# Cross-attention over 64 batches: in one slot of eight, the last chunk's store goes to SP as DMAs of 125 and 3 lines

## The chip, the cores and the metric

The kernel runs on one core of a Trainium2 chip. The metric is the device time of one execution in microseconds (us), lower is better; kernels are compared by the medians of their runs.

## The reference

For each of 64 batches, 512 rows of x (512 wide) attend to 77 rows of context (512 wide). The context rows are keys and values at once, and x is added to the result.

```python
# H_real = x: (64, 512, 512), H_fake = ctx_1024: (64, 77, 512), float32
scores = jnp.einsum('brd,bfd->brf', H_real, H_fake)
weights = jax.nn.softmax(scores, axis=-1)
context = jnp.einsum('brf,bfd->brd', weights, H_fake)
return H_real + context
```

## The kernel before

The host lays x and the context of a batch side by side, transposed, so that one batch is one block of 128 lines (partitions) of 2368 floats, 9472 bytes a line: x in four row tiles of four chunks of 128 columns each, then the context. One DMA of 128 lines brings a batch into `xc_sb`, of which there are eight, one a slot; batch b lives in slot b % 8 (`Batch.slot`), and `Batch.round` counts how often the slot has been used. The result of a batch stands in `out_sb` of the same slot, 128 lines of 2048 floats (8 KB), in four chunks of 512 floats (2 KB).

What happens to a batch: TensorE (PE) computes the scores (`score`, L267, 64 recorded matmuls), ScalarE (ACT) their exponentials with the row maxima that VectorE (DVE) has found (L358, L416), GpSimd (POOL) scales them (L224) and arranges the context (L209, L210), PE turns both (L277, L287), ACT and DVE split the turned tiles into a high and a low part (L323, L396), PE multiplies them (`attend`, L300, eight matmuls in four chunks), and DVE adds x to each chunk and writes it into `out_sb` (`add`, L391). Each addition raises `chunk_added` by one.

The engines run ahead of each other by hand-written steps: PE's step t turns the context of batch t-1, scores batch t, turns the weights of t-1 and attends for t-2. ACT's step t ends with `store` of batch t-2 (L348): it waits until `chunk_added` has all four chunks and issues one DMA of 128 lines of 8 KB. SP's stream is the loads: eight at the start (the first batch in five pieces, L162 and L165), then `reload` (L174 to L178), which waits until all four chunks of the batch eight before are added, since only then is the slot's x no longer needed, and issues the load of the next batch in this slot (L159). In the last two batches SP stores by chunk (L172). At its end SP waits for `stored` of every slot.

A DMA raises its semaphore by 16 in all when it has landed (`DMA = 16`). DVE's `add` of chunk 0 waits for `stored` of the slot (L389), so that it doesn't write over a result that is still being stored. What SP issues goes through DMA queue q1, what ACT issues through q10; q8 and q14 bring instructions.

Of the kernel before, what the change touches and what calls it, by code (L numbers as in the profile page):

```python
# [41 lines left out]
P = 128  # L42
UNROLL = 8
Q = 32
H = 64
DMA = 16
# [2 lines left out]
TILES = 4  # L49
CHUNKS = 4  # L50
LINE = 64


class Batch:
# [11 lines left out]
def cross_attention(nc, xcT, outT):  # L66
    B, _, W = xcT.shape
    K, T, C = KEYS, TILES, CHUNKS
    R = T * P
# [9 lines left out]
    with ExitStack() as stack:  # L79
# [57 lines left out]
        context_ready = semaphore("context_ready")  # L137
        chunk_added = semaphore("chunk_added")

        def tiles(bank):  # L140
            return bank[:, 0:T * K].rearrange("p (t k) -> p t k", t=T)

# [12 lines left out]
        @block.sync  # L155
        def _(sp):
            def load(b):
                if b.offset > 0:
                    sp.dma_start(xc_sb[b.slot][:], xcT[b.index]).then_inc(x_loaded[b.slot], DMA)  # L159
                    return  # L160

                sp.dma_start(xc_sb[0][:, T * R:W], xcT[0, :, T * R:W]).then_inc(first_ctx_loaded, DMA)  # L162
                for t in range(T):
                    rows = slice(t * R, t * R + R)
                    sp.dma_start(xc_sb[0][:, rows], xcT[0, :, rows]).then_inc(first_loaded[t] if t else x_loaded[0], DMA)  # L165

            def store_by_chunk(b):

                for c in range(C):
                    sp.wait_ge(chunk_added, b.index * C + c + 1)  # L170
                    part = slice(c * R, c * R + R)
                    sp.dma_start(outT[b.index, :, part], out_sb[b.slot][:, part]).then_inc(stored[b.slot], DMA)  # L172

            def reload(i, t):  # L174
                b = Batch(i, t)

                sp.wait_ge(chunk_added, (b.index - UNROLL) * C + C)
                load(b)  # L178

            for t in range(UNROLL):  # L180
                load(Batch(0, t))

            rounds = B // UNROLL - 1
            with sp.Fori(0, rounds) as i:
                for u in range(UNROLL):
                    reload(i, UNROLL + u)
            for t in range(UNROLL + rounds * UNROLL, B):
                reload(0, t)

            for t in range(B - 2, B):  # L190
                store_by_chunk(Batch(0, t))

            for s in range(UNROLL):
                by_chunk = s in ((B - 2) % UNROLL, (B - 1) % UNROLL)
                stores = len(range(s, B, UNROLL)) + (C - 1 if by_chunk else 0)
                sp.wait_ge(stored[s], stores * DMA)

        @block.gpsimd
# [120 lines left out]
        @block.scalar  # L319
        def _(act):  # L320
            def copy(out, in_):

                return nc.scalar.activation(out, in_, ACT.Copy)  # L323

            def high_ctx(b):
                stack0, stack1 = ctx[b.parity]
                act.wait_ge(ctx_turned, b.index + 1)
                if b.offset >= 2:

                    act.wait_ge(context_ready, b.index * C - C)  # L330
                copy(stack0[:], ctx_ps[:])
                copy(stack1[3 * Q:P, :], ctx_ps[0:Q, :]).then_inc(ctx_high_ready, 1)

            def high_probs(b):
                stack0, stack1 = pT[b.parity]
                act.wait_ge(probs_turned, b.index + 1)
                copy(stack1[0:3 * Q, :], pT_ps[0:3 * Q, :])

            def complete_probs(b):
                stack0, stack1 = pT[b.parity]  # L340

                copy(stack1[3 * Q:P, :], pT_ps[0:Q, :])
                copy(stack0[2 * Q:P, :], pT_ps[2 * Q:P, :]).then_inc(probs_high_ready, 1)

            def store(b):

                act.wait_ge(chunk_added, b.index * C + C)
                act.dma_start(outT[b.index], out_sb[b.slot][:]).then_inc(stored[b.slot], DMA)  # L348

            def exponentiate(b):  # L350

                act.wait_ge(neg_max_ready, b.index + 1)
                if b.offset >= 2:

                    act.wait_ge(probs_ready, b.index - 1)
                s = b.parity
                for r in range(T):
                    last = nc.scalar.activation(exps[s][:, r, :], tiles(scores[s])[:, r, :], ACT.Exp,  # L358
                                                bias=neg_max[s][:, r:r + 1], accum_out=row_sum[s][:, r:r + 1])
                last.then_inc(exps_ready, 1)  # L360

            def step(i, t):
                if t >= 1:
                    high_probs(Batch(i, t - 1))
                exponentiate(Batch(i, t))
                if t >= 1:
                    complete_probs(Batch(i, t - 1))
                high_ctx(Batch(i, t))
                if t >= 2:
                    store(Batch(i, t - 2))  # L370

            steps(act, step, end=B)
            high_probs(Batch(0, B - 1))
            complete_probs(Batch(0, B - 1))

        @block.vector
        def _(dve):

            nc.vector.memset(ones[:].bitcast(F32), 1.0).then_inc(ones_ready, 1)  # L379
            for s in range(2):  # L380
                for tile in (probs[s][:, :, K + Z:P], ctx_cols[s][:, :, K + Z:P], ctx[s][1][2 * Q:3 * Q, :].bitcast(F32)):
                    nc.vector.memset(tile, 0.0).then_inc(pads_zeroed, 1)

            def add(b, c):

                dve.wait_ge(context_ready, b.index * C + c + 1)
                if b.offset >= UNROLL and c == 0:

                    dve.wait_ge(stored[b.slot], b.round * DMA)  # L389
                out = out_sb[b.slot][:, c * R:c * R + R].rearrange("p (t r) -> p t r", t=T)  # L390
                nc.vector.tensor_tensor(out, context[c][:].rearrange("p (t r) -> p t r", t=T),  # L391
                                        x_sb[b.slot][:, :, c, :], ALU.add).then_inc(chunk_added, 1)

            def low(out, value, high):

                return nc.vector.tensor_tensor(out, value, high.bitcast(F32), ALU.subtract)  # L396

            def low_ctx(b):
                stack0, stack1 = ctx[b.parity]
                if b.offset >= 2:  # L400

                    dve.wait_ge(context_ready, b.index * C - C)
                dve.wait_ge(ctx_high_ready, b.index + 1)
                low(stack1[0:K, :], ctx_ps[0:K, :], stack0[0:K, :]).then_inc(ctx_low_ready, 1)

            def low_probs(b):
                stack0, stack1 = pT[b.parity]
                dve.wait_ge(probs_high_ready, b.index + 1)
                low(stack0[0:K, :], pT_ps[0:K, :], stack1[0:K, :]).then_inc(probs_low_ready, 1)

            def find_max(b):
                dve.wait_ge(scores_ready, b.index + 1)
                if b.offset >= 2:

                    dve.wait_ge(exps_ready, b.index - 1)
                nc.vector.tensor_reduce(neg_max[b.parity][:], tiles(scores[b.parity]), AX.X, ALU.max,  # L416
                                        negate=True).then_inc(neg_max_ready, 1)

            def invert_sum(b):
                dve.wait_ge(exps_ready, b.index + 1)  # L420
                if b.offset >= 2:

                    dve.wait_ge(probs_ready, b.index - 1)
                nc.vector.reciprocal(inv_sum[b.parity][:], row_sum[b.parity][:]).then_inc(inv_sum_ready, 1)  # L424

            def step(i, t):
                find_max(Batch(i, t))
                if t >= 1:
                    low_ctx(Batch(i, t - 1))

                if t >= 2:
                    for c in range(2):
                        add(Batch(i, t - 2), c)
                invert_sum(Batch(i, t))
                if t >= 2:
                    for c in range(2, C):
                        add(Batch(i, t - 2), c)
                if t >= 1:
                    low_probs(Batch(i, t - 1))

            steps(dve, step, peel=PEEL + UNROLL, rounds=ROUNDS - 1, end=B - 1)

            step(0, B - 1)
            low_ctx(Batch(0, B - 1))
            for c in range(2):
                add(Batch(0, B - 2), c)
            low_probs(Batch(0, B - 1))
            for c in range(2, C):
                add(Batch(0, B - 2), c)
            for c in range(C):  # L450
                add(Batch(0, B - 1), c)
# [29 lines left out]
```

## Time and profile before

| | |
|---|---|
| time, median of 3 runs | 360.42 us (360.3 to 360.69) |
| profiled execution: its own time | 360.58 us |
| profiled execution: span from first to last instruction | 358.7 us |
| TensorE's mean granted clock over the span | 0.996 |
| bytes read and written by the core | 77.59 MB and 67.11 MB |

The span leaves out what lies before the first and behind the last instruction, 1.9 us here. PE, DVE, ACT and POOL are the computing engines; the core has 16 DMA engines besides, over which each DMA is shared out. DMA shares are means over these 16, so that a share of 1.00 over 100 us is 1600 us of packets. The page cuts the span into 40 slices of 9 us each.

### The profile page before, as it was taken

The numbers are of one execution on the slowest core, as the hardware profiler recorded it, in microseconds if no ns is written. First come the engines' busy times: TensorE is split into PE (matmuls) and PEld (weight loads), VectorE is DVE, ScalarE is ACT, GpSimd is POOL, SyncE is SP. The second block draws the span as 40 slices with busy tenths as digits, with TensorE's granted clock in tenths as the row PEclk, the third lists the DMA queues.
The fourth block names the chain that finished last, engine by engine and source line by source line (L and its number), as shares of the span: only waits on it lengthen the run. The fifth ranks groups of instructions, "written<-read, shape, count | busy, mean of one in ns | idle before, by whom it ended". The sixth has DMA issues, their size and how long they took to land.

```text
span 358.7 us, 13808 instructions
## 1 busy us (share of the span) xinstructions
PE 340.2 (95%) x5132; PEld 294.3 (82%) x5132; DVE 277.4 (77%) x519; ACT 268.1 (75%) x833; POOL 116.9 (33%) x262
## 2 busy tenths in 40 slices
PE   8899999999999999999999999999999999999972
PEld 6788888888888888888888888887888878878851
DVE  1387888878888888888888888778777787787883
ACT  1787787778778877877787788777687787776860
POOL 1432443344234324433442343242332433423310
PEclk9999999999999999999999999999999999999998
DMA  7999999999999999999999999999999999998466
GB/s 249 430 412 426 422 427 422 423 424 425 429 427 425 427 426 425 426 432 426 427 425 425 428 429 426 425 426 428 426 429 425 427 427 424 428 430 348 164 274 214
DMA packets 19888, 144.93 MB, mean 404 GB/s; under 512 B 2208, under 2 KB 2336, under 8 KB 3872
## 3 DMA queue, kind: packets, MB, share of 16 engines
q1 hardware_dynamic: 10944, 79.70, 53.4%
q10 hardware_dynamic: 8928, 65.02, 43.1%
q8 instruction: 10, 0.16, 0.2%
q14 instruction: 6, 0.05, 0.0%
HBM read 77.59 MB, written 67.11 MB: 403 GB/s over the span
## 4 chain that ended last, share of the span: by engine, by line
PE 60%; DMA 30%; DVE 3%; ACT 3%; issue 2%; POOL 0%; DVEq 0%; ACTq 0%; SPq 0%; POOLq 0%
DMA xc_sb<-xcT 30%; PE scores L267 27%; PE context L300 19%; PE pT_ps L287 7%; PE ctx_ps L277 5%; DVE out_sb L391 2%; ACT exps L358 2%; PE context L249 2%; ACT pT L323 1%; DVE pT L396 0%; POOL probs L224 0%; DVE ctx L396 0%; DVEq L79 0%; ACTq L79 0%; DVE inv_sum L424 0%
## 5 line engine op out<-in xcount | busy, mean ns | idle before, releaser
L323 ACT ACTIVATE pT<-pT_ps 96x512 fp32r<-96x512 f32 (+2 forms) x192 | 113.5, 591 | 69.5 <-PE pT_ps L287 67.2
L391 DVE TENSOR_TENSOR out_sb<-context,xc_sb 128x512 f32<-128x512 f32 x256 | 164.3, 684 | 0.5
L267 PE MATMUL scores<-xc_sb 128*64 128x77 f32 x4096 | 152.6, 231 | 6.5 <-DMA xc_sb<-xcT 6.5
L267 PEld LDWEIGHTS scores<-xc_sb 128*64 128x64 f32 x4096 | 142.6, 136 | 19.3 <-DMA xc_sb<-xcT 11.9
L224 POOL TENSOR_TENSOR probs<-exps,inv_sum 128x308 f32<-128x308 f32 (+1 forms) x128 | 73.6, 598 | 226.3 <-DVE inv_sum L424 144.5
L300 PE MATMUL context<-pT,ctx 128*128 128x512 f32 x512 | 134.2, 404 | 0.8 <-issue 0.8
L300 PEld LDWEIGHTS context<-pT,ctx 128*128 128x128 f32 x512 | 91.4, 189 | 17.9 <-issue 1.2
L358 ACT ACTIVATE exps<-scores,neg_max 128x77 f32<-128x77 f32 x256 | 78.3, 317 | 8.1 <-DVE neg_max L416 8.1
L416 DVE TENSOR_REDUCE neg_max<-scores 128x4 f32<-128x308 f32 x64 | 30.6, 479 | 64.8 <-PE scores L267 64.8
L323 ACT ACTIVATE ctx<-ctx_ps 128x512 fp32r<-128x512 f32 (+1 forms) x128 | 75.7, 591 | 2.3
L358 ACT ACTIVATION_READ_ACCUMULATOR exps<-scores,neg_max 128x1 f32 x256 | 51.1, 200 | 0.0
L396 DVE TENSOR_TENSOR pT<-pT_ps,pT 77x512 fp32r<-77x512 f32 x64 | 43.3, 677 | 1.1 <-ACT pT L323 1.0
L287 PE MATMUL pT_ps<-identity,probs 128*128 128x128 f32 x256 | 41.9, 286 | 2.2 <-DVE pT L396 2.1
L396 DVE TENSOR_TENSOR ctx<-ctx_ps,ctx 77x512 fp32r<-77x512 f32 x64 | 43.3, 677 | 0.7 <-ACT ctx L323 0.6
L277 PEld LDWEIGHTS ctx_ps<-identity,ctx_cols 128*128 128x128 f32 x256 | 31.7, 140 | 9.2 <-POOL ctx_cols L210 0.8
L277 PE MATMUL ctx_ps<-identity,ctx_cols 128*128 128x128 f32 x256 | 38.6, 273 | 0.5 <-DVE ctx L396 0.5
L287 PEld LDWEIGHTS pT_ps<-identity,probs 128*128 128x128 f32 x256 | 26.7, 140 | 8.0 <-POOL probs L224 2.7
L209 POOL COPY ctx_cols<-xc_sb 128x308 f32<-128x308 f32 x64 | 28.6, 448 | 1.6 <-DMA xc_sb<-xcT 1.6
L210 POOL COPY ctx_cols<-xc_sb 128x180 f32<-128x180 f32 x64 | 21.9, 342 | 0.0
L424 DVE RECIPROCAL inv_sum<-row_sum 128x4 f32<-128x4 f32 x64 | 11.4, 178 | 7.2 <-ACT exps L358 2.9
L249 PE MATMUL context<-ones 128*128 128x512 f32 x12 | 5.5, 642 | 1.5 <-DVE ones L379 1.5
L249 PEld LDWEIGHTS context<-ones 128*128 128x128 f32 x12 | 3.8, 327 | 2.4 <-DVE ones L379 1.5
(11 smaller groups left out, 3.9 us busy)
## 6 DMA issues: line engine op xcount, KB each, us to landing
xc_sb<-xcT SPq DMA_DIRECT2D x63, 1184.0 KB, 21.4
outT<-out_sb ACTq DMA_DIRECT2D x62, 1024.0 KB, 18.5
outT<-out_sb SPq DMA_DIRECT2D x8, 256.0 KB, 3.0
xc_sb<-xcT SPq DMA_DIRECT2D x4, 256.0 KB, 4.2
xc_sb<-xcT SPq DMA_DIRECT2D x1, 160.0 KB, 2.3
```

The source lines that it names most:

```text
L209: nc.gpsimd.tensor_copy(cols[:, :, 0:K], source[:])
L210: nc.gpsimd.tensor_copy(cols[:, :, K:K + Z], source[:, :, Q:K]).then_inc(ctx_cols_ready, 1)
L224: last = nc.gpsimd.tensor_tensor(probs[b.parity][:, :, cols], source, scale.to_broadcast(list(source.shape)), ALU.mult)
L267: last = nc.tensor.matmul(tiles(scores[b.parity])[h, t, :], x_sb[b.slot][:, t, c, h], ctxT_sb[b.slot][:, c, :], start=(c == 0), stop=(c == ...
L277: last = nc.tensor.transpose(ctx_ps[:, c * P:(c + 1) * P], ctx_cols[b.parity][:, c, :], identity[:])
L287: last = nc.tensor.transpose(pT_ps[:, t * P:(t + 1) * P], probs[b.parity][:, t, :], identity[:])
L300: last = nc.tensor.matmul(context[c][:], ctx[b.parity][n][:, c * P:(c + 1) * P], pT[b.parity][n][:], start=(n == 0), stop=(n == 1))
L323: return nc.scalar.activation(out, in_, ACT.Copy)
L358: last = nc.scalar.activation(exps[s][:, r, :], tiles(scores[s])[:, r, :], ACT.Exp, bias=neg_max[s][:, r:r + 1], accum_out=row_sum[s][:, r ...
L391: nc.vector.tensor_tensor(out, context[c][:].rearrange("p (t r) -> p t r", t=T), x_sb[b.slot][:, :, c, :], ALU.add).then_inc(chunk_added, 1)
L396: return nc.vector.tensor_tensor(out, value, high.bitcast(F32), ALU.subtract)
L416: nc.vector.tensor_reduce(neg_max[b.parity][:], tiles(scores[b.parity]), AX.X, ALU.max, negate=True).then_inc(neg_max_ready, 1)
```

## The change

For slot 4 (`SPLIT`), ACT's `store` covers only the first three chunks of each line (1536 of 2048 floats). The fourth chunk is stored by SP in two DMAs, one of lines 0 to 124 (`BULK` = 128 // 5 * 5 = 125) and one of lines 125 to 127. SP issues them in `reload`, right behind the load into the same slot, for the batch eight before; the chunks have been waited for already. Batch 60, the last one in slot 4, gets them behind the last load, with a wait of its own. Slot 4 thus has three store DMAs a batch, which the counts of `stored` follow.

```diff
+SPLIT = 4
+FEW = 5
...
+        BULK = P // FEW * FEW
+        assert B % UNROLL == 0 and SPLIT < (B - 2) % UNROLL
+
+        def stores_of(slot):
+            return 3 if slot == SPLIT else 1
...
+            def store_rest(b, index):
+
+                part = slice(C * R - R, C * R)
+                for lines in (slice(0, BULK), slice(BULK, P)):
+                    sp.dma_start(outT[index, lines, part], out_sb[b.slot][lines, part]).then_inc(stored[b.slot], DMA)
+
             def reload(i, t):
                 b = Batch(i, t)
 
                 sp.wait_ge(chunk_added, (b.index - UNROLL) * C + C)
                 load(b)
+                if b.slot == SPLIT:
+                    store_rest(b, b.index - UNROLL)
...
+            last = Batch(0, B - UNROLL + SPLIT)
+            sp.wait_ge(chunk_added, last.index * C + C)
+            store_rest(last, last.index)
             for t in range(B - 2, B):
                 store_by_chunk(Batch(0, t))
...
-                stores = len(range(s, B, UNROLL)) + (C - 1 if by_chunk else 0)
+                stores = len(range(s, B, UNROLL)) * stores_of(s) + (C - 1 if by_chunk else 0)
...
-                act.dma_start(outT[b.index], out_sb[b.slot][:]).then_inc(stored[b.slot], DMA)
+                whole = slice(0, C * R - R if b.slot == SPLIT else C * R)
+                act.dma_start(outT[b.index, :, whole], out_sb[b.slot][:, whole]).then_inc(stored[b.slot], DMA)
...
-                    dve.wait_ge(stored[b.slot], b.round * DMA)
+                    dve.wait_ge(stored[b.slot], b.round * stores_of(b.slot) * DMA)
```

SP, in the loop over rounds of eight batches, at slots 4 and 5. `xc_sb4` is the block of slot 4, the ISA rows are waits and address arithmetic. Before:

```order
L159 ISA [waits chunk_added]
L159 DMA xc_sb4<-xcT 128x2368
L177 ISA
L159 ISA [waits chunk_added]
L159 DMA xc_sb5<-xcT 128x2368
```

After:

```order
L168 DMA xc_sb4<-xcT 128x2368
L187 ISA
L187 DMA outT<-out_sb4 125x512
L187 ISA
L187 DMA outT<-out_sb4 3x512
L192 ISA
L168 ISA [waits chunk_added]
L168 DMA xc_sb5<-xcT 128x2368
```

The two stores stand between the load of slot 4 and the wait ahead of the load of slot 5.

ACT, in the steps ahead of its loop, where batch 4 is stored. After:

```order
L343 ACTIVATE pT1_1<-pT_ps 32x512
L343 ACTIVATE pT1_0<-pT_ps 64x512
L343 ACTIVATE ctx0_0<-ctx_ps 128x512 [waits context_ready,ctx_turned]
L343 ACTIVATE ctx0_1<-ctx_ps 32x512
L369 DMA outT<-out_sb4 128x1536 [waits chunk_added]
```

The store stands where it stood; before, it was `128x2048`.

## Rows read from the trace of the kernel before

**Rows 1.** The page: PE's busy time, and its slices and DMA's, in tenths

```profile
PE 340.2 (95%) x5132; PEld 294.3 (82%) x5132; DVE 277.4 (77%) x519; ACT 268.1 (75%) x833; POOL 116.9 (33%) x262
...
DMA  7999999999999999999999999999999999998466
```

**Rows 2.** Chain of waits, 120 to 162 us: start, duration, what

```profile
124.34 2.31 PE scores L267 x64
126.65 0.59 PE pT_ps L287 x4
127.23 1.86 PE context L300 x8
129.09 0.44 PE ctx_ps L277 x4
129.53 2.31 PE scores L267 x64
```

**Rows 3.** Busy by stretch: length, engines' busy us, PE's clock, DMA share, GB/s

```profile
20.00:200.00 180.00, 180.00 (x2794) 157.43 (x2793) 148.72 (x278) 144.19 (x448) 63.53 (x140) 1.00 1.01 425
200.00:339.00 139.00, 133.21 (x2012) 115.06 (x2010) 109.94 (x205) 106.38 (x335) 45.38 (x100) 1.00 0.97 410
...
200.00:300.00 100.00, 96.28 (x1452) 83.29 (x1450) 79.60 (x149) 77.07 (x244) 32.67 (x72) 1.00 1.01 427
```

**Rows 4.** Waits (us, times, longest): whole span, then before 200 us, SP's; the additions

```profile
PE scores L267 <- DMA xc_sb<-xcT: 6.5, 22, 0.4
...
PE scores L267 <- DMA xc_sb<-xcT: 0.4, 1, 0.4
...
SPq L159 <- DVE out_sb L391: 271.0, 56, 14.0
...
L391 DVE TENSOR_TENSOR out_sb<-context,xc_sb 128x512 f32<-128x512 f32 x256 | 164.3, 684 | 0.5
```

**Rows 5.** The chain's last two loads, and L159's issues from 213 us on

```profile
213.76 25.75 DMA xc_sb<-xcT
...
312.48 26.81 DMA xc_sb<-xcT
339.29 0.04 issue
...
L159 SPq DMA_DIRECT2D xc_sb<-xcT x19: 332/333/333, 213.8 to 312.5; - x19
```

**Rows 6.** The page's DMA issues: count, KB each, median us to landing

```profile
xc_sb<-xcT SPq DMA_DIRECT2D x63, 1184.0 KB, 21.4
outT<-out_sb ACTq DMA_DIRECT2D x62, 1024.0 KB, 18.5
```

**Rows 7.** Load queue q1 at 324:326.5, 326.5:329 and 329:339: packets, MB, share

```profile
q1 hardware_dynamic: 34, 0.21, 20.0%
...
q1 hardware_dynamic: 7, 0.05, 4.7%
...
q1 hardware_dynamic: 16, 0.13, 3.3%
```

**Rows 8.** Both queues from 200 to 300 us

```profile
DMA packets 5438, 42.69 MB, mean 427 GB/s; under 512 B 605, under 2 KB 605, under 8 KB 605
...
q1 hardware_dynamic: 2719, 22.88, 54.1%
q10 hardware_dynamic: 2719, 19.81, 47.0%
```

**Rows 9.** GB/s in 40 slices of 0.6 us, from 335 to 359 us

```profile
GB/s 180 398 398 382 398 30 27 27 14 55 423 396 410 423 68 68 41 27 27 437 423 437 437 270 328 300 198 372 372 304 352 399 386 253 48 27 24 27 0 0
```

**Rows 10.** The chunk stores, L172: duration, first and last issue, time to landing

```profile
L172 SPq DMA_DIRECT2D outT<-out_sb x8: 332/333/527, 348.1 to 353.1; - x8
...
DMA to landing us min/median/max: 2.9/3.0/5.2
```

**Rows 11.** Stretches with 2-KB packets, 3.2:5.2 and 351.3:355 us

```profile
DMA packets 323, 0.58 MB, mean 290 GB/s; under 512 B 40, under 2 KB 40, under 8 KB 323
q1 hardware_dynamic: 323, 0.58, 95.6%
...
DMA packets 727, 1.35 MB, mean 365 GB/s; under 512 B 79, under 2 KB 79, under 8 KB 723
q1 hardware_dynamic: 722, 1.32, 102.8%
```

## The prediction

> **What bounds the kernel now.** I read the page first, then the chain of waits, the busy table by stretch, the waits, and last the DMA view, stretch by stretch. In the page's busy shares and slices TensorE (PE) is busy for 95% of the span, and the DMA slices stand at 9 from the second to the thirty-sixth [rows 1]. Both look full, so the question is which of them sets the end. The chain of waits in the middle gives TensorE's own pace: batch after batch its scores start 5.19 us apart (124.34, then 129.53) with no gap [rows 2]. The table by stretch says when that ends: from 20 to 200 us PE is busy 180.00 of 180 us, from 200 to 339 us only 133.21 of 139, with the granted clock at 1.00 in both [rows 3]. What came in between is a load: of 6.5 us that the scores wait for x data, 0.4 lie before 200 us [rows 4], and the last two links of the chain are loads, one of 25.75 us issued at 213.76 and one of 26.81 us issued at 312.48 [rows 5]. From the first of these issues to the last there are 19 [rows 5], so 18 batches lie between the landings at 239.51 and 339.29: 99.78/18 = **5.54 us a batch**, 0.35 more than PE needs. From about 200 us the loads set the pace.
>
> The next question is whether all 16 DMA engines set it. A batch loads 1184 KB and stores 1024 KB [rows 6], on each engine 8 packets of 9472 B and 8 of 8192 B, 141.3 KB (thousand bytes). From 200 to 300 us the core moved 427 GB/s [rows 3], that is 26.7 GB/s an engine, and 141.3 KB at that rate take 5.29 us, not 5.54. So the data of an average engine arrive faster than whole batches do: a batch is complete only when its slowest engine is. The end of the trace shows that engine by itself. From 324 to 326.5 us the load queue q1 still shows 34 packets, from 326.5 to 329 only 7, and from 329 to 339 us 16, of which 14 carry the 0.13 MB (14 x 9472 B) [rows 7]. These took 3.3% of 16 x 10 us = 5.28 us, 377 ns each, and come one every 10/14 = 0.7 us, a packet of the stores between each two: a single engine. The average load packet between 200 and 300 us took 54.1% of 1600 us over 22.88 MB/9472 B = 2416 packets, 358 ns; the store packet 47.0% of 1600 us over 2418, 311 ns [rows 8]. So **one engine is about 5% slower per packet than the others**, falls behind by 5.54 - 5.28 = 0.26 us a batch, and holds the last load until 339.29, while the others had finished their loads by 326.5 (one perhaps by 329). The last slices agree: 27 to 32 GB/s, one engine's rate, in the slices just before 339.3 us and again from 343 to 346 us [rows 9].
>
> After 339.29 the path is 13.8 us of compute to the last chunk store (issued 353.1), which lands 5.2 us later at 358.3; other chunk stores landed in 2.9 to 3.0 us [rows 10]. The 5.2 is the slow engine again, working off its stores.
>
> **The change, part by part.** For slot 4 (batches 4, 12, ... 60, eight of them) ScalarE's store shrinks from 8 KB to 6 KB a line, and SP stores the remaining 2 KB a line as two DMAs. What matters is how these fall on the engines. The code cuts 128 lines to a multiple of 5; I read it as five equal shares, 25 lines on each of five engines, and the 3 lines apart. No row of before shows a DMA of other than 128 lines.
>
> *What every engine saves.* The two packet sizes give the slope: (358 - 311) ns over 1.25 KB = 37.6 ns per KB, and a rest of 10 ns. Eight store packets shrink by 2 KB each: 8 x 75 ns = 0.60 us per slot-4 batch, on the slow engine 0.60 x 377/358 = 0.63 us.
>
> *What the five engines add.* 25 packets of 2 KB. Lower end: 2 x 37.6 + 10 = 85 ns by the slope. Upper end: from 3.2 to 5.2 us the 283 2-KB packets took 95.6% of 32 us, 108 ns each; in the tail stores 643 took 102.8% of 59.2 us, 95 ns each [rows 11]. I take 85, since the slope comes from the loaded stretch in which the new packets will run. 25 x 85 = 2.12 us, less 0.60: net 1.52 us for each of five engines per slot-4 batch. The 3 lines are one or three packets more, 0.1 us, neglected.
>
> *The slow engine outside the five.* Seven slot-4 stores (batches 4 to 52) are issued ahead of the last load's landing: 339.3 - 7 x 0.63 = 334.9 us. All eight are ahead of the end: its work ends at 358.3 - 8 x 0.63 = 353.3.
>
> *The five.* They finish the last load at 326.5 + 7 x 1.52 = 337.1 us. So they take over as the last by 2.2 us, and of the 4.4 us that the slow engine gives back on the loads 2.2 remain.
>
> *Tail.* 337.1 + 13.8 = 350.9 us for the last chunk's issue. It lands between 2.9 us (no backlog) and 5.2 us (the backlog of before) later. The slow engine then has 353.3 - 350.9 = 2.4 us of work left, itself included; I take 4: 354.9. The span of before ended 0.4 us behind the landing, so the span is 355.3. The profiled execution had 360.58 us for a span of 358.7, 1.9 outside it, and stands 0.16 above the median of 360.42. That makes 355.3 + 1.9 - 0.2 = **357.0 us**, 0.95% faster.
>
> *Costed at nothing.* SP's two further issues take 0.33 us each like its others [rows 10]; behind them stands the load of slot 5, which waits for the next batch's chunks more than 5 us later anyway, and SP sits in that wait for 271 us in all [rows 4]. Two more DMAs must have landed before VectorE (DVE) writes slot 4 again. The 125 lines stand behind the load of the same slot, 26.8 us to landing [rows 5], plus at worst 25 packets taking turns with stores, 25 x (85 + 311) ns = 9.9: 36.7 us. DVE comes back after 8 x 5.54 less its four additions of 0.68, 41.6 us [rows 4]. So 4.9 us of cover; without it, the overrun would stall DVE in one batch of eight. The same turns could delay the loads of slots 5 to 7 on the five by some us, regained when their store queues run empty; next to the last load, in slot 7, this can leave 1 to 2 us, which the range holds. ScalarE waits for no landing, and its instruction count is the same.
>
> The Trainium skill, page "DMA: Bandwidth & Descriptors", section "Why a DMA increments its semaphore by 16 and not by 1", says that such a DMA runs on the largest number of engines up to 16 that divides the lines: 5 for 125 lines and 3 for 3, and always the lowest-numbered ones. By that rule three of the five would carry one line more, 8 x 85 ns = 0.7 us over the kernel, and the even draw used below would not hold. In its section "Latency and other measured facts" the same page names engines 7 and 15 as usually the slower ones, which would put the slow engine outside. Its cause there belongs to another kind of queue, and no row here numbers an engine.
>
> **Rivals.**
>
> *R1, the slow engine is one of the five (slower).* Nothing in the rows says which engine is slow. If it carries 25 lines, it gains no relief but 1.52 x 377/358 = 1.60 us per slot-4 batch, 8 x 1.60 = 12.8 us, all on the path since it is busy to the end: 360.4 + 12.8 = **373.2 us**. It decides from the first slot-4 batch after 200 us on. For it: an even draw hits it 5 times in 16. Against it: it needs five equal shares, to which I give 0.65.
>
> *R2, the five become the bound in full.* If 25 small packets cost more than 85 ns because they read lines that other engines' stores are reading too, the last load comes later: at 108 ns net 2.10 us, 326.5 + 14.7 = 341.2 us, 1.9 behind before. With 13.8 and 2.9 to 4 behind it the last landing is at 357.9 to 359.0, and the time (0.4 and 1.7 more, as above) **360.0 to 361.1 us**. From 97 ns on the loads gain nothing ((339.3 - 326.5)/7 = 1.83 us net); the kernel is slower from 108 ns on with the 4 us of tail, from 114 ns with the 2.9.
>
> *R3, the slowness belongs to the lines, not to the engine.* The slow engine's packets all come from its own lines of on-chip memory. If reading and writing these is what is slow, sending them through another engine takes the delay along; or the 125 lines are shared out so that every engine keeps eight. Then nothing is relieved: **359.5 to 361 us**. For it: load and store packets of that engine are both slow. Against it: they move in opposite directions, and only the engine is common to both with certainty.
>
> **How the numbers follow.** Forecast 0.60; R1 0.65 x 5/16 = 0.20; R2 0.10; R3 0.10. A measurement of this kernel can tell about 0.2% (0.7 us) from no change. Forecast wholly faster; R2 0.02 faster, 0.04 same, 0.04 slower; R3 same; R1 slower. Together faster 0.62, same 0.14, slower 0.24. The range: below, 353.3 for the slow engine's work with a last chunk just behind it, 353.3 + 0.4 + 1.7 = 355.4, and a little less if the five were done with their loads nearer to 325: 355.0. Above, it takes in R2 and R3 up to 361.5. R1, 0.20, is left out.
>
> **What would show it.** Right: the loads between 200 and 300 us are issued 5.45 to 5.5 us apart instead of 5.54; the stretches at 27 GB/s ahead of the last load's landing shorten from 10 us to a few or give way to ones near 5 x 27 = 135 GB/s; the last load lands at 336 to 338.5 us; PE waits less after 200 us; q1 gains some 1024 small packets and q10 keeps its count with 2.1 MB less. R1: a pace of 5.7 to 5.8 us and longer 27 GB/s stretches. R2: 2-KB packets well above 85 ns and a last load at 340 us or later. R3: the pace stays at 5.54. The prediction is wrong above all if the slow engine takes part in the 125-line store, or if another engine is as slow in the next execution.

## The result, and the profile after

The changed kernel takes **378.31 us** (377.31 to 378.55, 4 runs) against 360.56 us (360.3 to 360.75, 4 runs) of the kernel before: a ratio of 1.0487, 95% interval 1.0471 to 1.0502, **17.8 us slower**. Forecast were 357.0 us. The profiled execution took 378.55 us, its span is 376.7. Executions more than 1.5% above a kernel's fastest are left out of the medians, ranges and ratios below.

The page of the changed kernel, busy shares, slices and DMA issues (answering to [rows 1] and [rows 6]):

```profile
PE 344.4 (91%) x5132; PEld 299.1 (79%) x5132; DVE 277.6 (74%) x519; ACT 268.2 (71%) x833; POOL 117.1 (31%) x262
...
DMA  7999999999999999998999999996999999995258
...
DMA packets 20976, 144.93 MB, mean 385 GB/s; under 512 B 2272, under 2 KB 2400, under 8 KB 5984
...
xc_sb<-xcT SPq DMA_DIRECT2D x63, 1184.0 KB, 25.2
outT<-out_sb ACTq DMA_DIRECT2D x54, 1024.0 KB, 10.6
```

The bytes are the same, 144.93 MB. The packets under 512 B mark the landing of a DMA on an engine: before there were 2208, 16 for each of 138 DMAs. They rose by 2272 - 2208 = 64, that is by 8 in each of eight rounds: 5 + 3, so the DMA of 125 lines does run on five engines and that of 3 lines on three. The two queues have moved apart in a way that the diff doesn't say: a load now takes 25.2 us to land (21.4 before), a store 10.6 (18.5 before).

Busy by stretch in the changed kernel (answering to [rows 3]; columns as there). After 100 us PE is no longer full, and its granted clock isn't either:

```profile
20.00:100.00 80.00, 80.00 (x1259) 70.00 (x1259) 66.02 (x124) 64.60 (x199) 29.08 (x64) 1.00 1.01 422
100.00:200.00 100.00, 92.16 (x1384) 80.51 (x1381) 74.95 (x139) 71.99 (x226) 30.89 (x68) 0.98 0.99 408
200.00:300.00 100.00, 93.16 (x1414) 81.17 (x1414) 76.07 (x142) 73.59 (x231) 32.54 (x72) 0.98 0.97 397
```

The waits of the changed kernel (us, times, longest; [rows 4] had 6.5 us in 22 waits of at most 0.4):

```profile
PE scores L287 <- DMA xc_sb<-xcT: 22.3, 16, 5.6
```

And its chain of waits, at the two longest of these waits (answering to [rows 5]), with the load issues from the first to the second:

```profile
224.41 30.85 DMA xc_sb<-xcT
255.26 0.04 issue
255.31 4.00 PE scores L287 x64
...
315.77 31.49 DMA xc_sb<-xcT
347.27 0.04 issue
347.31 4.17 PE scores L287 x64
...
L168 SPq DMA_DIRECT2D xc_sb<-xcT x17: 332/333/378, 224.4 to 315.8; - x17
```

Before, from 200 us on, every batch waited for its load a little; now 18.1 of the 22.3 us lie in four waits of 3.8 to 5.6 us, those of batches 21, 29, 45 and 61. All four are in slot 5, whose load is the first one behind the 125 lines; batches 37 and 53, in the same slot, hardly wait. Between the two landings shown, 255.26 and 347.26 us, lie 16 batches (17 issues), so the pace is 92.0/16 = 5.75 us a batch: R1's sign, 5.7 to 5.8. Scores that took 2.31 us [rows 2] take 4.00 and 4.17 after these two waits, since the granted clock of these stretches is near the lower of its two levels, 1.2 GHz:

```profile
255.30:259.30 4.00, 3.99 (x65) 3.91 (x66) 0.00 (x0) 0.00 (x0) 1.81 (x4) 0.57 1.01 427
...
347.30:351.50 4.20, 4.19 (x65) 4.11 (x66) 0.00 (x0) 0.00 (x0) 1.82 (x4) 0.54 0.06 25
```

Who holds these loads back stands in the packets of four stretches, 280:287, 287:293, 331:336 and 336:342 us:

```profile
DMA packets 358, 2.78 MB, mean 397 GB/s; under 512 B 45, under 2 KB 45, under 8 KB 45
...
DMA packets 324, 2.38 MB, mean 397 GB/s; under 512 B 35, under 2 KB 35, under 8 KB 60
...
DMA packets 279, 2.14 MB, mean 429 GB/s; under 512 B 31, under 2 KB 31, under 8 KB 31
...
DMA packets 267, 1.79 MB, mean 298 GB/s; under 512 B 34, under 2 KB 34, under 8 KB 59
```

and in the two stretches ahead of the last pair, 320:325 and 325:331:

```profile
DMA packets 350, 2.08 MB, mean 416 GB/s; under 512 B 35, under 2 KB 35, under 8 KB 137
...
DMA packets 320, 2.54 MB, mean 424 GB/s; under 512 B 34, under 2 KB 34, under 8 KB 35
```

The packets of 2 KB are those under 8 KB less those under 2 KB: none, then 25, then again none, then 25. Twenty-five are one engine's share of 125 lines. The other 103 packets of a round, 102 + 1 in the last two lines, lie well ahead of them, with a gap between. So the engine that comes last has a share: **the slow engine is one of the five**, which was R1. It has no 26th packet, so it isn't among the three that take the 3-line DMA.

The wait for slot 5's load at 347 us is the last one. The load after next, issued at 326.5 us, takes 28.7 us and lands at 355.2, over 4 us before PE scores its batch at 359.5. And in the tail no engine moves anything for a while, unlike before [rows 9]; GB/s from 355.3 to 376.7 us in 40 slices of 0.54 us:

```profile
xc_sb<-xcT SPq DMA_DIRECT2D x1, 1184.0 KB, 28.7
...
GB/s 0 107 383 490 383 352 245 31 0 0 0 115 264 276 345 433 218 123 119 80 4 490 475 337 413 318 375 306 226 211 375 345 287 383 329 379 410 214 8 0
```

The four zeros ahead of the end are 2.1 us in which the slow engine stands still too.

### The profile page after: what moved, and what is told of

Its sections match the earlier page's. It is cut to its first block, busy times and chain, and to the rows that moved or that the text cites. A ratio compares the mean times of both kernels' runs of the same rounds, so it can differ in the third digit from the quotient of the medians.

```text
span 376.7 us, 13854 instructions
## 1 busy us (share of the span) xinstructions
PE 344.4 (91%) x5132; PEld 299.1 (79%) x5132; DVE 277.6 (74%) x519; ACT 268.2 (71%) x833; POOL 117.1 (31%) x262
## 2 busy tenths in 40 slices
DMA packets 20976, 144.93 MB, mean 385 GB/s; under 512 B 2272, under 2 KB 2400, under 8 KB 5984
## 4 chain that ended last, share of the span: by engine, by line
DMA 47%; PE 41%; DVE 4%; issue 3%; ACT 3%; SPq 1%; DVEq 0%; ACTq 0%
DMA xc_sb<-xcT 47%; PE scores L287 21%; PE context L320 12%; PE pT_ps L307 5%; DVE out_sb L412 3%; PE ctx_ps L297 3%; ACT exps L379 2%; ACT pT L343 1%; DVE ctx L417 0%; SPq L174 0%; DVE pT L417 0%; ACTq L81 0%; DVEq L81 0%; DVE inv_sum L445 0%; SPq L168 0%
## 5 line engine op out<-in xcount | busy, mean ns | idle before, releaser
L287 PE MATMUL scores<-xc_sb 128*64 128x77 f32 x4096 | 157.3, 235 | 22.4 <-DMA xc_sb<-xcT 22.3
L287 PEld LDWEIGHTS scores<-xc_sb 128*64 128x64 f32 x4096 | 147.3, 140 | 34.8 <-DMA xc_sb<-xcT 26.9
## 6 DMA issues: line engine op xcount, KB each, us to landing
xc_sb<-xcT SPq DMA_DIRECT2D x63, 1184.0 KB, 25.2
outT<-out_sb ACTq DMA_DIRECT2D x54, 1024.0 KB, 10.6
```

What stands on the lines that cost most here:

```text
L287: last = nc.tensor.matmul(tiles(scores[b.parity])[h, t, :], x_sb[b.slot][:, t, c, h], ctxT_sb[b.slot][:, c, :], start=(c == 0), stop=(c == ...
```

## The experiments

R1 had priced its case at 373.2 us. Two things were to be settled: what the other 5 us are, and whether the slow engine is relieved where it is left out. Times are medians with their range, ratios are to the kernel before, run beside on the same chip (360.3 to 360.7 us in all sets, on three chips).

**The move to SP's queue alone.**

```diff
-            return 3 if slot == SPLIT else 1
+            return 2 if slot == SPLIT else 1
...
-                for lines in (slice(0, BULK), slice(BULK, P)):
+                for lines in (slice(0, P),):
```

> The changed kernel, but SP stores slot 4's last chunk in one DMA of 128 lines instead of 125 and 3: the chunk still moves from ScalarE's queue to SP's, and every engine keeps eight of its lines. Theory U (uneven shares onto five engines, among them the slow one, cost the time): the loss goes, 360 to 361.5 us, and the loads after 200 us stay 5.54 us apart on average. Theory Q (the move to SP's queue, behind and ahead of the loads, costs it): still 370 us or more.

Measured 365.36 us (364.35 to 367.4), ratio 1.016 (1.0127 to 1.0192). Neither theory fits: the shares cost the larger part, 378.3 - 365.4 = 12.9 us (9.8 by the second set of the changed kernel, below), and the move costs 5.0 (365.4 against 360.3 us beside it) with every engine's bytes unchanged. Its queues show the same shift as the changed kernel's:

```profile
xc_sb<-xcT SPq DMA_DIRECT2D x63, 1184.0 KB, 22.9
outT<-out_sb ACTq DMA_DIRECT2D x54, 1024.0 KB, 9.9
```

What is lost is seen in its tail. GB/s from 349 to 353 us, in 40 slices of 0.1 us:

```profile
GB/s 614 307 369 430 369 614 246 246 0 0 61 0 0 0 82 0 0 0 0 0 0 0 0 0 0 0 0 0 0 0 0 0 0 655 655 0 573 655 82 573
```

Before, some engine moved data in nearly every slice up to the last landing [rows 9]. Here none does for some 2 us: the stores have been done early, between the loads, and nothing is left for the slow engine while the last batches are computed. Its work is the same, but it now stands still at the end instead of storing. The profiled execution, 364.35 us, lies 3.8 above that of before; the standstill is about half of this, and the rest isn't resolved.

**The five shares in the store queue.** ScalarE issues the same two DMAs right behind its own store.

```diff
-                if b.slot == SPLIT:
-                    store_rest(b, b.index - UNROLL)
...
+                if b.slot == SPLIT:
+                    part = slice(C * R - R, C * R)
+                    for lines in (slice(0, BULK), slice(BULK, P)):
+                        act.dma_start(outT[b.index, lines, part],
+                                      out_sb[b.slot][lines, part]).then_inc(stored[b.slot], DMA)
```

> The changed kernel with the same DMAs of 125 and 3 lines, but ScalarE issues both, right behind its own store, so that they stand in its store queue q10 and not among the loads. Theory W (only the added work on the slow engine counts, 1.60 us in each of eight rounds, 12.8 us): 372 to 374 us, and the changed kernel's further 5 us come from the loads standing behind 25 packets that take turns with stores. Rival (queue makes no difference, the packets themselves are dearer): 377 to 379 us, as the changed kernel.

Measured 374.55 us (372.24 to 375.05), ratio 1.0381 (1.034 to 1.0422), just above W's 372 to 374. The roles of the queues turn round, and the waits for loads are nearly gone. Instead DVE waits for stores, and ScalarE is held by the issues of its own stores (L364), of which one takes 7.1 us:

```profile
PE scores L282 <- DMA xc_sb<-xcT: 1.2, 1, 1.2
...
DVE out_sb L412 <- DMA outT<-out_sb: 5.9, 7, 1.4
...
ACT pT L338 <- issue: 22.2, 5, 6.3
...
L364 ACTq DMA_DIRECT2D outT<-out_sb x62: 338/366/7140, 21.6 to 357.4; - x62
...
xc_sb<-xcT SPq DMA_DIRECT2D x63, 1184.0 KB, 14.9
outT<-out_sb ACTq DMA_DIRECT2D x54, 1024.0 KB, 34.8
```

So packets added to one queue speed the other queue up. The loss, 14.2 us, stays within 2 us of the 12.8 of added work, and the same chunk in one DMA of 128 lines costs nothing in this queue (360.49 us, below): here too the loss hangs on the shares. How much of it is the slow engine's work and how much ScalarE's standing still isn't separated.

**Half the bytes, the same number of packets.**

```diff
-                part = slice(C * R - R, C * R)
+                part = slice(C * R - R // 2, C * R)
...
-                whole = slice(0, C * R - R if b.slot == SPLIT else C * R)
+                whole = slice(0, C * R - R // 2 if b.slot == SPLIT else C * R)
```

> The changed kernel with half the bytes: SP stores the last 1 KB of each line of slot 4 (again 125 and 3 lines) and ScalarE the 7 KB before. The number of packets on the five engines stays 25, each about 47 ns instead of 85. Work added on the slow engine: 25 x 47 ns less 8 x 37 ns, times 1.05, 0.9 us a round, 7.4 us in all. If the delay from taking turns goes by packets, the further 5 us stay: 372 to 374 us. If all of the loss goes by bytes: half of 17.9 us, about 369 us.

Measured 372.85 us (370.31 to 373.61), ratio 1.0325 (1.0286 to 1.0364). The price by bytes alone, about 369, lies below every run. The other one fits: 7.4 us of added work, and the further 5 us that stay.

**The same bytes in a quarter of the packets.** Against the first experiment, SP stores whole lines 96 to 127 instead of the last 2 KB of all.

```diff
-                part = slice(C * R - R, C * R)
-                for lines in (slice(0, P),):
-                    sp.dma_start(outT[index, lines, part], ...
+                for lines in (slice(P - Q, P),):
+                    sp.dma_start(outT[index, lines, :], ...
...
-                whole = slice(0, C * R - R if b.slot == SPLIT else C * R)
-                act.dma_start(outT[b.index, :, whole], ...
+                lines = slice(0, P - Q if b.slot == SPLIT else P)
+                act.dma_start(outT[b.index, lines, :], ...
```

> As many bytes through SP as in the run with one 128-line DMA (365.4 us), in a quarter of the packets: in slot 4 ScalarE stores lines 0 to 95 whole and SP lines 96 to 127 whole, 8 KB each, two packets an engine instead of eight. If the loss of that run comes from packets of SP's queue each giving up a turn to the stores, a quarter of it or little more is left: 360.5 to 362.5 us. If it comes from the bytes or from the move as such: 364 to 366 us.

Measured 365.24 us (365.12 to 365.4), ratio 1.0129 (1.0114 to 1.0144): a miss, the same as with eight packets of 2 KB. The price isn't one per turn alone. The waits are many and short here, few and longer there (first this kernel's, then that of the first experiment):

```profile
PE scores L286 <- DMA xc_sb<-xcT: 11.5, 19, 1.9
...
PE scores L287 <- DMA xc_sb<-xcT: 11.0, 8, 3.6
```

Both come to 11 us. Loads take 25.2 us to land here and stores 10.9, as far apart as in the changed kernel, with two packets more an engine in SP's queue. As an estimate, a packet put among the loads costs them its own time and one turn of a store. Two packets of 8 KB cost 2 x (311 + 311) ns = 1.2 us a round; eight of 2 KB cost up to 8 x (85 + 311) ns = 3.2 us, but loads can catch up once the stores have run dry. Why the two totals are equal stays open.

**Four shares, 124 and 4 lines, on SP.**

```diff
-FEW = 5
+FEW = 4
...
-        BULK = P // FEW * FEW
+        BULK = (P - 1) // FEW * FEW
```

> The changed kernel with 124 and 4 lines, in four shares of 31 lines. In the trace of the changed kernel the slow engine's burst has 25 packets and no line of the 3-line DMA. If shares go to the same first engines each time, that makes it the fourth or the fifth. Fifth (it is now left out): it is relieved by 0.63 us a round, the four others take 8 more per round than they have as slack (2.0), 355 to 361 us. Fourth: it carries 32 lines, 2.2 us a round and the turns, 381 to 385 us.

Measured 369.51 us (369.35 to 370.99, three of four runs), ratio 1.0274 (1.0242 to 1.0306): a miss, between the two ranges. Its GB/s from 330 to 367 us, in 40 slices of 0.9 us, has stretches at 106, 113 and 121:

```profile
GB/s 425 417 420 443 407 442 335 336 423 433 106 113 121 410 422 313 102 72 239 416 407 142 71 20 277 368 246 97 69 197 427 416 365 326 221 361 339 379 376 78
```

That is four engines at 27 (4 x 27 = 108): the four with shares are now the last, each with 32 small packets among its loads, and a single wait for a load grows to 6.1 us:

```profile
PE scores L287 <- DMA xc_sb<-xcT: 13.2, 4, 6.1
```

The dose was too large to say what leaving the slow engine out is worth.

**Four shares in the store queue.** The same 124 and 4 lines, issued by ScalarE as in the second experiment.

> Slot 4's last chunk in 124 and 4 lines (four shares), both issued by ScalarE behind its own store, in the store queue. Theory: the slow engine is the fifth of those that such DMAs fill first, so four shares leave it out; and small packets in the store queue delay no load, since there they take the turns of 8-KB packets. The slow engine saves 0.63 us a round and the four others use up their slack: 355 to 358.5 us, faster than before. Rival (the slow engine is not relieved, or the four become the bound even so): 360 us or more.

Measured 365.59 us (364.12 to 368.17, three of six runs), ratio 1.0148 (1.011 to 1.0185): a miss. The profiled execution is one of the three left out, at 370.72 us, and what it shows need not be all there in the others. Its scores wait 1.6 us for loads in all; ScalarE itself stands still, as in the second experiment. Its DMA issues, and the longer of its kinds of wait:

```profile
L368 ACTq DMA_DIRECT2D outT<-out_sb x16: 282/410/7776, 43.2 to 353.4; - x16
...
ACT pT L338 <- issue: 18.0, 3, 8.3
```

The issue of one DMA, 0.41 us as a rule, took 7.8 us, and ScalarE computed nothing for 8.3.

**The cut alone, in the store queue.** Against the second experiment.

```diff
-            return 3 if slot == SPLIT else 1
+            return 2 if slot == SPLIT else 1
...
-                    for lines in (slice(0, BULK), slice(BULK, P)):
+                    for lines in (slice(0, P),):
```

> Control for the kernel before it: slot 4's last chunk as one DMA of 128 lines issued by ScalarE, so that only the cut of the store into 6 KB and 2 KB is left of the change. No engine gets more bytes and no load stands behind it: 360 to 361 us by every theory. Anything above 361.5 us would say that the cut itself costs.

Measured 360.49 us (359.59 to 361.07), ratio 0.999 (0.9978 to 1.0002), as expected. Loads land early here too (14.0 us instead of 21.4), and stores late (26.5):

```profile
xc_sb<-xcT SPq DMA_DIRECT2D x63, 1184.0 KB, 14.0
outT<-out_sb ACTq DMA_DIRECT2D x54, 1024.0 KB, 26.5
```

Yet the time is that of before. This fits the standstill of the first experiment: as long as the slow engine is never idle, the order of its loads and stores needn't matter.

**The changed kernel again.**

> The changed kernel once more, beside the others on the same chip. 376 to 379 us; the engine that is last to land should again show 25 small packets in a round.

Measured 375.2 us (374.07 to 379.02), ratio 1.0433 (1.0388 to 1.0479), 3.1 us less than the first set and just below the range. So the time of this kernel, and each difference taken from it, is good to some 3 us. The last small packets of its late rounds are again 25 by themselves, on another chip than the share experiments above.

**Which engine, and engine or lines.** In the kernel before, slot 4's store is cut by lines, all 8 KB long: 112 lines in one DMA (seven an engine) and the other 16 in DMAs of four (or five) lines.

```diff
+            starts = list(range(P - 16, P, FEW))
+            return [slice(0, P - 16)] + [slice(p, min(p + FEW, P)) for p in starts]
...
+                for lines in pieces(b.slot):
+                    act.dma_start(outT[b.index, lines, :], out_sb[b.slot][lines, :]).then_inc(stored[b.slot], DMA)
```

> The kernel before; in slot 4 ScalarE stores lines 0 to 111 in one DMA (seven lines an engine) and lines 112 to 127 in four DMAs of four lines, 8 KB a line throughout. Theory (the slow engine is the fifth one): it moves seven store packets instead of eight, 0.32 us less in each of eight rounds, four engines eleven, within their slack, and no load stands behind anything: 357.5 to 359.5 us. If the slow engine is one of the first four it moves three more: 366 to 369 us. If slowness goes with the lines: 360 to 361 us.

> As the kernel before it, but lines 112 to 127 go in DMAs of 5, 5, 5 and 1 lines. The lines are the same; by the theory the fifth engine now moves 7 + 3 = 10 packets instead of 7, 2 more than in the kernel before the change: 8 x 2 x 0.32 = 5.2 us, 364.5 to 367 us. If the slow engine is not the fifth, or slowness goes with the lines: as the kernel with four-line DMAs, within 1 us.

Measured: four lines 360.58 us (359.08 to 363.08), ratio 1.0012 (0.9994 to 1.0031); five lines 366.44 us (365.66 to 366.85), ratio 1.0168 (1.015 to 1.0187). Both issue five DMAs over the same lines. What differs is who moves them, and one line of 8 KB less or more for the fifth engine is worth 5.9/8/3 = 0.25 us, near a store packet's 0.31. So the slow engine is the **fifth** that such DMAs fill, and slowness goes with the engine, since the lines are the same. The four-line time alone, 360.6, would have fitted slow lines as well; that the five-line one isn't within 1 us of it decides. Not all of the 5.9 need be the engine: ScalarE is held by issues for 5.4 us near the end of the five-line version, for 3.2 in the four-line one. There this takes up the relief of 2.6 us expected of it, since these issues stand in the chain that ended last. The four-line version's issues, then its wait and that of the five-line one:

```profile
L357 ACTq DMA_DIRECT2D outT<-out_sb x94: 258/365/1432, 21.8 to 347.1; - x94
...
ACT pT L331 <- issue: 3.2, 1, 3.2
...
ACT pT L331 <- issue: 5.4, 1, 5.4
```

**The same in two slots.** `SPLITS = (1, 5)`.

> Four-line DMAs as above in two slots of eight, 1 and 5. The slow engine saves 0.64 us a round (5.1 in all), the first four carry 1.9 us more a round, which uses up nearly all of their slack of 2.1: 356 to 360 us. If they become the bound, it is slower than the version with one slot.

Measured 373.79 us (372.79 to 377.44, five of six runs), ratio 1.0379 (1.0344 to 1.0413): a miss of the range, 356 to 360, and slower than with one slot by far more than the first four engines' bytes explain. Issues of up to 3.1 us, several in a row, hold ScalarE up, for 32.2 us in all:

```profile
L357 ACTq DMA_DIRECT2D outT<-out_sb x126: 258/376/3064, 21.2 to 364.2; - x126
...
ACT pT L331 <- issue: 32.2, 7, 8.1
```

**Half the dose.** As the five shares in the store queue, but in DMAs of 68 and 60 lines.

```diff
-        BULK = P // FEW * FEW
+        BULK = 68
```

> ScalarE issues slot 4's last chunk (2 KB a line) in DMAs of 68 and 60 lines behind its store of 6 KB a line. By the sharing seen so far 68 lines fall on four engines (17 each) and 60 on fifteen (4 each), so the slow fifth engine has 4 small packets instead of 8 and saves 0.31 us a round, while the first four have 21 and take 1.1 us more, half their slack. Theory that leaving the slow engine out relieves the kernel: 357.5 to 359.5 us against 360.5 of the version with 128 lines. If the saved work only postpones stores, or the first four set the end: 360 to 362 us.

Measured **358.06 us** (357.71 to 358.13), ratio 0.9933 (0.992 to 0.9946): faster than before, by 2.5 us, and than the cut alone by as much (ratio 0.999). The estimate had the slow engine save 8 x 0.31 = 2.5 us. The gain isn't in the computing: the last addition begins at 350.69 us, in the cut alone at 349.98. It lies in what follows. GB/s of the tail, first the cut alone (335 to 358.7 us), then this version (335 to 356):

```profile
GB/s 373 442 42 28 28 14 183 474 359 377 380 38 41 28 28 442 429 429 415 259 322 356 145 373 360 318 370 370 377 346 69 31 21 24 28 24 24 28 14 0
...
GB/s 468 453 187 125 140 140 109 304 417 449 363 289 152 121 129 113 62 47 273 472 421 343 460 289 320 374 129 382 258 363 390 359 355 371 367 211 51 27 16 0
```

In the cut alone one engine, at 14 to 31 GB/s, stores by itself for the last 4.7 us; here for about one. This version beats both kernels. Sparing the slow engine does relieve the kernel, in a small dose and where the packets hinder no load.

## Why the prediction was wrong

- **The bound** was named rightly: one engine some 5% slower than the rest holds the loads from 200 us on. Engine or lines (R3) was open; the runs with DMAs of four and of five lines decide for the engine (360.6 against 366.4 us).
- **Five shares** were read rightly from the code: 64 more landing marks, 25 packets in a share.
- **The step that failed** is "*The slow engine outside the five*", with all that hangs on it: 334.9 and 353.3 us for its work. It has one of the five shares, and its work doesn't fall by 0.63 us a round but rises, by R1's estimate by 1.60; the measured pace of 5.75 us a batch instead of 5.54 is 1.7 a round. R1 said this, with a chance of 0.20. The even draw gives 5/16 = 0.31; the factor 0.65 on five equal shares took it down although the code's 125 already spoke for five.
- By the Trainium skill, page "DMA: Bandwidth & Descriptors", section "Why a DMA increments its semaphore by 16 and not by 1", 125 lines run on five engines and 3 lines on three, the lowest-numbered of the 16. The trace agrees with the counts, 5 + 3 landing marks a round. If they are the lowest-numbered, which no trace here shows, the slow engine is number 4, counted from 0. The same page's section "Latency and other measured facts" names engines 7 and 15 as usually the slower, and suspects another kind of queue; by that count the slow engine here is neither.
- **R1's price**, 373.2 us, was too low by 5 in the first set and by 2 in the second (375.2). Its mechanism, 12.8 us of added work, has the right size: the step from 128 lines to 125 and 3 on SP is 12.9 or 9.8 us by the two sets. That the first is so near 12.8 is in part luck. What it lacked is the move to SP's queue, 5.0 us, measured with one DMA of 128 lines. The prediction had seen that the packets take turns with stores and put it under "*Costed at nothing*", as a delay of 1 to 2 us next to the last load, in slot 7. The loads of slots 6 and 7 did catch up, as it said, but slot 5's came late enough to make PE wait 5.6 us at 347 us, and what the stores brought forward are missed for wasn't counted: work for the slow engine in the tail.
- PE's low clock behind three of the four long waits (4.0 to 4.2 us for scores instead of 2.3) is inside these parts and wasn't tried apart.
- **SP's two issues** cost nothing, as said, in SP's queue (at most 0.38 us). With the same two DMAs in ScalarE's queue, an issue of its own store behind them took up to 7.1 us.
- That the five could become the bound (R2) didn't come up; the 2-KB packets between 200 and 300 us took 84 ns in the median, near the 85 assumed. With four shares it did, for the first four.

## What to carry to other kernels

Where DMA is the bound, ask which engine lands last and how a DMA's lines are shared out, before shifting bytes from one engine to another: a share meant to spare the slow engine can fall on it, and only a trace of the shares tells. The two queues here moved the same number of packets where both had work (2719 each in 100 us [rows 8]), so a queue that is given more packets than the other falls behind, and what waits for it waits longer. Neither queue is free of cost: in SP's the loads came late, in ScalarE's the issues held the engine. And look whether the slowest engine has something to do until the end.

## What the runs showed of the hardware that wasn't expected

- One of 16 DMA engines took about 5% longer per load packet (377 against 358 ns); the average rate of 427 GB/s hid it. On the chip of the four- and five-line runs it is the fifth that such DMAs fill; the changed kernel's second set, on another chip, leaves the fourth or the fifth, and the gain of the last version, on a third, fits the fifth.
- The issue of a DMA isn't always 0.3 to 0.4 us: with the small packets in the same queue it took up to 7.1 us (five shares) and 7.8 us (four shares) on ScalarE, and the engine computed nothing meanwhile. What sets it off wasn't tried. The longest of L368 in the fastest version took 3.8 us.

```profile
L368 ACTq DMA_DIRECT2D outT<-out_sb x16: 308/353/3815, 44.5 to 339.6; - x16
```

- Putting a few stores' packets into the one or the other queue moved the median landing times of both by 4 to 16 us (loads 21.4 to 14.9 or 25.2, stores 18.5 to 34.8 or 10.6) with the same bytes, and packets of 8 KB did it as those of 2 KB did; as the cut alone shows (14.0 and 26.5 us at 360.49 us), that by itself needn't change the time.
